# First-level banks of eight rows by half the columns, in a three-level wavelet convolution on one Trainium2 core

## What was changed

Before, each of the two banks held four of a strip's eight first-level rows, all 112 columns. Now each holds all eight rows, and 56 of the columns. The own products of a column group then go to one bank with twice the columns in one instruction, but for group 3, which lies across both. The outer products of a bank still touch four of its rows; a group that lies across the banks is done twice, in two portions, and the second comes after unit 0's inner products and waits for the first by two new semaphores. `n1_out` and the load of the level's filter tile wait for the second portion.

```diff
+    HB = HC // 2
@@ load_tw1
-                wait(sp, l1_done, at(1, ch, -1))
+                wait(sp, l1_done, at(2, ch, -2))
@@ n1_out
-                wait(act, l1_done, at(1, ch, 1))
+                wait(act, l1_done, at(2, ch, 2))
                 wait(act, xadd_done, at(PARTS, ch))
-                nc.scalar.activation(N1[0:P, :].rearrange("p (b n) -> p b n", b=2), A2[0:P, :, 0:4 * HC], ACT.Copy,
-                                     scale=0.5 / (S_X * S_W)).then_inc(n1_evac, 1)
+                src = A2[0:P, :, 0:8 * HB].rearrange("p b (r c) -> p b r c", r=8)
+                dst = N1[0:P, :].rearrange("p (r b c) -> p b r c", r=8, b=2)
+                nc.scalar.activation(dst, src, ACT.Copy, scale=0.5 / (S_X * S_W)).then_inc(n1_evac, 1)
@@ tensor engine
+            def columns_1(g, b):
+                a0, a1 = max(16 * g - 4, HB * b), min(16 * g + 20, HB * b + HB)
+                return a0 - HB * b, a1 - HB * b, a0 - (16 * g - 4), a1 - (16 * g - 4)
+
             def own_1(ch, groups, begun):
                 for g in groups:
-                    a0, a1 = max(16 * g - 4, 0), min(16 * g + 20, HC)
-                    w0, w1 = a0 - (16 * g - 4), a1 - (16 * g - 4)
                     for part, wp in PRODUCTS:
+                        lhs = (XL1 if part else XH1)[:, g, SHIFT:SHIFT + 128]
                         for b in range(2):
-                            lhs = (XL1 if part else XH1)[:, g, SHIFT:SHIFT + 128]
-                            op = add(bank_view(A[b], 4, HC)[:, :, a0:a1], lhs,
-                                     weights(TW1, ch, ALL, 4 + 4 * b, 8 + 4 * b, wp, w0, w1), begun[b])
+                            a0, a1, w0, w1 = columns_1(g, b)
+                            if a0 < a1:
+                                op = add(bank_view(A[b], 8, HB)[:, :, a0:a1], lhs,
+                                         weights(TW1, ch, ALL, 4, 12, wp, w0, w1), begun[b])
                 return op
 
-            def outer_1(ch):
-                for g in range(NG):
-                    a0, a1 = max(16 * g - 4, 0), min(16 * g + 20, HC)
-                    w0, w1 = a0 - (16 * g - 4), a1 - (16 * g - 4)
+            def outer_1(ch, b):
+                for g in range(4):
+                    g_top, g_bottom = (g, 3 + g) if b == 0 else (3 + g, g)
+                    a0, a1, w0, w1 = columns_1(g_top, b)
+                    c0, c1, x0, x1 = columns_1(g_bottom, 1 - b)
                     for part, wp in PRODUCTS:
                         t = XL1 if part else XH1
-                        add(bank_view(A[1], 4, HC)[:, :, a0:a1], t[TOP, g, 2 * SHIFT:2 * SHIFT + 128],
-                            weights(TW1, ch, TOP, 0, 4, wp, w0, w1), [True])
-                        op = add(bank_view(A[0], 4, HC)[:, :, a0:a1], t[BOTTOM, g, 0:128],
-                                 weights(TW1, ch, BOTTOM, 12, 16, wp, w0, w1), [True])
-                op.then_inc(l1_done, 1)
+                        top = add(bank_view(A[b], 8, HB)[:, 4:8, a0:a1], t[TOP, g_top, 2 * SHIFT:2 * SHIFT + 128],
+                                  weights(TW1, ch, TOP, 0, 4, wp, w0, w1), [True])
+                        bottom = add(bank_view(A[1 - b], 8, HB)[:, 0:4, c0:c1], t[BOTTOM, g_bottom, 0:128],
+                                     weights(TW1, ch, BOTTOM, 12, 16, wp, x0, x1), [True])
+                return top, bottom
+
+            def outer_1_first(ch):
+                top, bottom = outer_1(ch, 0)
+                top.then_inc(top1_done, 1)
+                bottom.then_inc(bottom1_done, 1)
+
+            def outer_1_second(ch):
+                wait(pe, top1_done, at(1, ch, 1))
+                wait(pe, bottom1_done, at(1, ch, 1))
+                for op in outer_1(ch, 1):
+                    op.then_inc(l1_done, 1)
@@ period
                 outer(ch, 0, begun[0])
                 if ch > 0:
-                    outer_1(ch - 1)
+                    outer_1_first(ch - 1)
                 inner(ch, 0, begun[0])
+                if ch > 0:
+                    outer_1_second(ch - 1)
                 haar_1(ch)
@@ after the last period
-            outer_1(C - 1)
+            outer_1_first(C - 1)
+            outer_1_second(C - 1)
```

More of the change, by code:

```diff
@@ L140, in build @@
         bottom_done = sem("bottom_done")
+        top1_done = sem("top1_done")
+        bottom1_done = sem("bottom1_done")
         o_done = sem("o_done")
```

## What the kernel has to compute

```python
# x: (8, 96, 224, 224) f32; KS = 5; three levels; everything is depthwise
def _L0_conv_ref(x, base_w, base_b, base_scale, wconv_w, wscale):
    cur, level_coeffs = x, []
    for i in range(3):
        co = haar2d(cur)                       # (B, C, 4, h, w): ll, lh, hl, hh, half the size
        cur = co[:, :, 0]
        flat = dwconv(co.reshape(B, C * 4, h, w), wconv_w[i]) * wscale[i]
        level_coeffs.append(flat.reshape(B, C, 4, h, w))
    next_ll = 0
    for i in reversed(range(3)):
        co = level_coeffs[i].at[:, :, 0].add(next_ll)
        next_ll = ihaar2d(co)
    return dwconv(x, base_w) * base_scale + base_b + next_ll

x = x + _L0_conv_ref(_gn(x), ...)              # _gn: group norm, 32 groups of 3 channels
```

## The kernel as it stood

| | |
|---|---|
| time, median of 3 | 1913.69 us (1912.77 to 1921.07) |
| the profiled execution's own time, and its span | 1896.92 us, 1894.5 us |
| PE busy | 1786.4 us (94%), 41696 instructions |
| PE weight loads busy | 1659.9 us (88%) |
| DVE, ACT, POOL busy | 1485.2 (78%), 1013.6 (54%), 961.1 us (51%) |
| PE's longest waits by a line, whole span | 37.4 us (once, on the first statistics), 16.3, 16.2, 7.0, 6.4 us |
| mean granted clock of the PE | 0.992 |

### Its profile

One profiled execution on the slowest core, in us unless ns is written; L12 is line 12 of the kernel. 1 busy time (PEld: TensorE's weight loads), 2 busy tenths in 40 slices (PEclk: granted clock), 3 DMA queues, 4 the chain that ended last, 5 costly groups with the idle time before them and its releaser, 6 DMA issues.

```text
span 1894.5 us, 92764 instructions
## 1 busy us (share of the span) xinstructions
PE 1786.4 (94%) x41696; PEld 1659.9 (88%) x41696; DVE 1485.2 (78%) x2790; ACT 1013.6 (54%) x1584; POOL 961.1 (51%) x966
## 2 busy tenths in 40 slices
PE   0898999999999999999999999999999999999997
PEld 0787888999989988988999999999999899999996
DVE  7777777788878877877888878888878788788864
ACT  7466675455545554545555555555555555555552
POOL 0254445464646454554545555554546465555545
PEclk9999999999999999999999999999999999999999
DMA  7677777767666766676676667767677667766643
GB/s 150 157 221 224 221 214 205 210 182 206 194 190 191 207 173 198 188 211 177 184 203 192 200 194 196 204 189 203 195 204 197 201 196 201 196 196 198 197 126 111
DMA packets 149080, 364.77 MB, mean 193 GB/s; under 512 B 24800, under 2 KB 61664, under 8 KB 148000
## 3 DMA queue, kind: packets, MB, share of 16 engines
q1 hardware_dynamic: 148688, 358.86, 67.1%
HBM read 194.56 MB, written 164.20 MB: 189 GB/s over the span
## 4 chain that ended last, share of the span: by engine, by line
POOL 38%; issue 37%; PE 22%; DMA 1%; DVE 1%; SPq 0%; DVEq 0%; POOLq 0%; ACT 0%
POOL X L352 30%; PE O L729 13%; POOL N L343 8%; PE A L729 4%; PE S L722 3%; PE S L742 1%; DMA table<-XHL 1%; PE S L754 0%; DVE XHL L544 0%; DMA TW<-table 0%; DMA out<-X 0%; DVE X L696 0%; POOL XHL L360 0%; DMA XN<-in_base_scale 0%; DVE XN L522 0%
## 5 line engine op out<-in xcount | busy, mean ns | idle before, releaser
L729 PE MATMUL O<-TW,XHL 128*128 128x192 f16 (+3 forms) x24192 | 1155.3, 217 | 24.6 <-issue 16.2
L729 PEld LDWEIGHTS O<-TW,XHL 64*128 64x128 f16 (+1 forms) x24192 | 1014.9, 96 | 102.5 <-issue 65.4
L352 POOL TENSOR_TENSOR X<-X,N 112x448 f32<-112x448 f32 x762 | 763.3, 1041 | 7.5
L343 POOL TENSOR_TENSOR N<-N 112x448 f32<-112x448 f32 x192 | 194.2, 1032 | 885.2 <-ACT N L436 885.2
L592 DVE TENSOR_TENSOR XHL<-S,XHL 128x448 f16<-128x448 f32 x672 | 395.0, 619 | 240.4 <-ACT XHL L399 239.9
L399 ACT ACTIVATE XHL<-S 128x448 f16<-128x448 f32 x672 | 335.0, 541 | 381.2 <-PE S L722 305.6
L615 DVE SCALAR_TENSOR_TENSOR X<-O,X 112x896 f32<-112x896 f32 (+2 forms) x480 | 481.7, 1004 | 71.3 <-PE O L729 67.7
L551 DVE BATCH_NORM_STATS2 ST<-X 112x6 f32<-112x448 f32 x768 | 440.4, 614 | 30.3 <-DMA X<-in_x 28.2
L729 PE MATMUL A<-TW,XH 64*128 64x80 f16 (+5 forms) x8256 | 399.7, 198 | 11.0 <-issue 11.0
L423 ACT ACTIVATE XN<-X,NB,RG 112x1024 f32<-112x1024 f32 (+1 forms) x288 | 386.9, 1376 | 1.3 <-DVE SQ L587 1.3
L729 PE MATMUL A<-TW,XL 64*128 64x96 f16 (+6 forms) x4128 | 368.8, 199 | 5.4 <-issue 5.2
(11 more groups left out here) (58 smaller groups left out, 330.9 us busy)
## 6 DMA issues: line engine op xcount, KB each, us to landing
X<-in_x SPq DMA_DIRECT2D x384, 392.0 KB
out<-X SPq DMA_DIRECT2D x384, 392.0 KB
TW<-table SPq DMA_DIRECT2D x384, 72.0 KB
TW<-table SPq DMA_DIRECT2D x384, 30.0 KB
table<-EC SPq DMA_DIRECT2D x6, 720.0 KB, 5.9
table<-EC SPq DMA_DIRECT2D x4, 600.0 KB, 5.5
table<-EC SPq DMA_DIRECT2D x2, 735.0 KB, 6.5
table<-X SPq DMA_DIRECT2D x1, 579.0 KB, 14.6
```

The lines of the kernel that those rows point to most:

```text
L343: op = nc.gpsimd.tensor_tensor(v, v, n, ALU.add)
L352: op = nc.gpsimd.tensor_tensor(v, v, n, ALU.add)
L729: op = nc.tensor.matmul(bank, lhs, rhs, start=not begun[0], stop=True, skip_group_check=True)
```

## Expected

PE, busy 94% of the span, was taken as the bound. Own products saving 0.1 to 0.15 us, against outer products' 0.09 and waits' 0.02, left 0 to 0.05 us a period saved: 1911 us, range 1897 to 1929.

## Timing with the edit

Faster: a run takes 0.61% less time than it did.

| | before | after |
|---|---|---|
| time, median of 8 runs | 1911.35 us (1904.45 to 1921.07) | 1899.43 us (1890.10 to 1907.23) |
| ratio, 95% interval | | 0.9939 [0.9911, 0.9967] |

The change gains 0.6%, some 12 us, with an interval from 6 to 17 us. The two profiled executions do not show the gain. So the two are compared by stages and not by their spans.

The account below looks back on a forecast made before the run.

Parts of the forecast that it names:

- PE bounds the kernel, so what counts is what PE pays for a period: Whole kernel: PE is busy 94% of the span at clock 0.992, so its cost over 96 periods sets the time.
- almost without gaps: PE's instruction stream: instructions were said to follow one another with almost no idle time between them.
- The own products save 0.15 us a period, or 0.09 us if they pay by the column: First-level own products, 24 instructions for 42 on 3840 columns: 1.72 us before, 1.57 or 1.63 us after.
- The 76 ns for a product of 192 columns: Own products: price read from the rows before, twelve products of 192 columns taking 0.91 us.
- The other bound: Own products: 1.63 us a period after the change if wide products pay by the column as the 80-column rows do.
- The outer products cost 0.09 us more: Outer products, 48 for 42 in unequal pairs: 0.96 us against 0.87 us if the wider of a pair sets its time.
- Two more semaphore waits, 0.02 us: Between the outer portions: two further waits cost some 0.02 us, each covered by other matmuls of about 0.4 us.
- ACT's move to `N1` begins 0.4 us later without a PE stall: ACT's `n1_out` starts some 0.4 us later; two units of own products precede the dependent matmuls, so no PE stall.
- Net 0 to 0.05 us a period: Sum of the terms per period: 0 to 0.05 us saved, 0 to 5 us for the kernel.
- The way to slower: New waits stall PE 0.1 us each, unequal pairs cost 0.09 us, 0.1 saved: 0.19 us a period, about 1932 us.

## Review

### Why the prediction was right in its range and missed most of the gain

The prediction was no difference to speak of, 1911 us in 1897 to 1929, with a chance of 0.47 for a change within 0.5% and of 0.29 for a larger gain; measured were 1899.43 us against 1911.35, a gain of 0.6%. So the time lies in the range, 2.4 us above its lower end, but most of the gain came by a way that the prediction did not have. The main cause is that the PE loses less time in waits for the next block of its own program, and in the half clock behind some of them, when a period has 12 matmuls and 12 weight loads fewer. What shows it: with the wide own products split in two again, which restores the count of instructions and adds 2.9 us of matmul time, the gain was gone (ratio 1.0037, against 0.9939), and of the 24 us between the two kernels' profiled executions 14 were such waits and some 9 the half clock. With seven eighths of the data transfers left out, which took these waits from 40.3 to 4.2 us in the kernel before, the lead of the changed kernel shrank from 12 to 1.9 us. Not shown is how much the waits fell between the kernels before and after themselves, since the one profiled execution before was 14 us faster than its median (40.3 us of waits, against 36.3 after); nor whether the count of instructions does it, or their pace, or where the blocks end.

Step by step:

- "PE bounds the kernel, so what counts is what PE pays for a period": right, but only its matmuls were added up. A period without stalls takes 18.231 us, 1750 us for 96 of them; the kernel took 1911, and 1834 with seven eighths of the transfers left out; start and end are in both. The trace before had 40.3 us of PE waits named "issue" in four lines of its waits view, each a small number, and these were passed over as "almost without gaps". This is the step that failed.
- The own products save 0.15 us a period, or 0.09 us if they pay by the column: measured 0.044 us. The 76 ns for a product of 192 columns were a misread row: it merges six products of 192 columns, 82 ns apart, with six of 160, 69 ns apart. With these two prices the same sum saves 0.06 us. The other bound does not follow from its own rule: at 0.21 us for six products of 80 columns, the 3840 columns cost 1.68 us and not 1.63, which saves 0.04 us.
- The outer products cost 0.09 us more, since the wider of a pair sets its time: measured 0.02 us for both portions with the inner products between them, and 0.439 us for the first portion instead of 0.48. The two sides of PE each went at their own pace: beside three products of 80 columns, which took 0.11 us, three of 48 were done after 0.08 us and the next one began. Over a portion both sides have 960 columns, so neither holds up the other.
- Two more semaphore waits, 0.02 us, covered by 0.4 us of other matmuls: nothing of note is left of them. In the kernel after no wait of a first-level matmul for another one is above 0.2 us in the whole run.
- ACT's move to `N1` begins 0.4 us later without a PE stall: its wait for PE rose from 123.4 to 163.5 us, 0.42 us a period, and PE's stages behind it kept their medians, as forecast.
- Net 0 to 0.05 us a period from the matmuls: measured 0.023, 2.2 us in all. That the sum was right is luck, since two wrong terms cancelled. The other 9 to 10 us were the missing term.
- The way to slower, two waits of 0.1 us and full price for the unequal pairs: neither came about.

How the stalls depend on instructions is not a fixed price for each. With twelve matmuls more a period than in the changed kernel (the wide own products split) the time rose by 19 us, 3 of them matmul time; with twenty-four more (all own products split) by 48 us, 11 of them matmul time. So stalls and half clock grew by some 16 and 37 us. Between the kernels before and after, the same twelve gave 9 to 10 us; the changed order of the outer portions may have taken part of it back. With the first portion moved ahead of unit 0's outer products the kernel took 1892.6 us, ratio 0.9896, but its interval overlaps that of the change, so that part stays open.

### What to carry to other kernels

Where an engine runs a long unrolled program of tiny instructions beside heavy DMA traffic, count its instructions as well as its columns: a form that does the same columns in fewer instructions was worth several times its matmul time here. Look for merged rows before taking a price from one: the shape that it shows may be that of a part of it only. Read the waits named "issue" on the bounding engine, and set the sum of undisturbed stages against the whole time; what lies between, start and end apart, needs a term of its own. And where two profiled executions disagree with the timed medians, compare medians of stages over all periods, since the scatter of stalls is larger than such a change.

### What the runs showed of the hardware that was not expected

- Program blocks of 16.4 KB (queue q8) come late under load: PE waited for them 24 to 76 us in a run at 183 to 191 GB/s of HBM traffic, and 2 to 4 us at 53 GB/s with as many blocks.
- A stall can cost twice: behind 3.37 us of idle time the granted clock stood at 0.50 for the next 6 us. Over the profiled executions the mean clock goes with the stalls, from 0.998 with 2 to 4 us of waits for issue to 0.986 and 0.987 with 51 and 76.
- The upper and lower 64 rows of the PE array are not held in step: beside three products of 80 columns, which took 0.106 us in the one half as in three equal pairs, the other half was done with three of 48 columns after 0.080 us and began its next product.
- Semaphore waits that were reached long before cost the PE nothing that can be seen: 2304 of them added 96 instructions, the other 2208 stand on weight loads, and the undisturbed period was 18.209 us against 18.208.
